# Query projection in an attention block: rope halves of four heads stacked in one tile, and spread to their rows by DMA

## The edit

The first chunk of the first group stays as it was. Every other chunk (nine of them) is projected in four stacked tiles: `n0` and `n1` hold the latent rows of two heads each, `rl` the first rope halves of all four heads, `rh` the second ones. The weights are laid out for this by strided copies. VectorE splits `n0` and `n1` into hi and lo and multiplies `rl` and `rh` by cos and by sin; GpSimd combines and makes the lo part, ScalarE the hi part, all on tiles of 128 rows. 24 DMAs per chunk move the parts inside SBUF to the rows of `q_hi` and `q_lo`. The tables of cos and sin become 128 rows high and are loaded later; a smaller table serves the first chunk. Some steps of the plan shift.

```diff
-HI_DELAY = 4
+HI_DELAY, LO_DELAY = 2, 3
-    q_first, q_then = (10, 13, 16, 18, 22, 25, 28, 30), (3, 5, 7, 9, 16, 19, 28, 30)
+    stacked_first = (("rl", 0, 10), ("rh", 0, 13), ("n0", 0, 16), ("n1", 0, 19),
+                     ("rl", 1, 22), ("rh", 1, 25), ("n0", 1, 28), ("n1", 1, 31))
+    stacked_then = (("rl", 0, 3), ("rh", 0, 5), ("n0", 0, 8), ("n1", 0, 12),
+                    ("rl", 1, 18), ("rh", 1, 20), ("n0", 1, 24), ("n1", 1, 29))
-    for i in range(HG):
-        put(i - 1, "q", 0, HG + i)
+    for at, kind in enumerate(("n0", "rl", "rh", "n1")):
+        put(at - 1, kind, 0, 1)
...
+            def move_pair(g, c, kind):
+                which = ("n0", "n1").index(kind)
+                part = slice(c * CH, (c + 1) * CH)
+                sp.wait_ge(n_hi_done, 2 * chunk(g, c) + which + 1)
+                for half in range(2):
+                    sp.dma_start(q_hi[g % 2][0:KVL, 2 * which + half, part].bitcast(F32),
+                                 n_hi[half * KVL:(half + 1) * KVL, :].bitcast(F32)).then_inc(n_hi_out, 16)
+                sp.wait_ge(side_free, dve_pieces(SEQ[kind, g, c]))
+                for half in range(2):
+                    sp.dma_start(q_lo[g % 2][0:KVL, 2 * which + half, part].bitcast(F32),
+                                 n_lo[half * KVL:(half + 1) * KVL, :].bitcast(F32)).then_inc(n_lo_out, 16)
+            def move_turned(g, c, q, tiles, ready, out):
+                part = slice(c * CH, (c + 1) * CH)
+                sp.wait_ge(ready, 2 * chunk(g, c) + 2)
+                for n, tile in enumerate(tiles):
+                    for j in range(HG):
+                        sp.dma_start(q[g % 2][KVL + n * HALF:KVL + (n + 1) * HALF, j, part].bitcast(F32),
+                                     turned[j * HALF:(j + 1) * HALF, tile, :]).then_inc(out, 16)
+            for k in range(N_CHUNKS):
+                g, c = divmod(k + 1, NCH)
+                if k == 0:
+                    move_pair(g, c, "n0")
+                    move_pair(g, c, "n1")
+                move_turned(g, c, q_hi, (1, 3), r_hi_done, r_hi_out)
+                if k > 0:
+                    move_pair(g, c, "n0")
+                move_turned(g, c, q_lo, (0, 2), r_lo_done, r_lo_out)
+                if k > 0:
+                    move_pair(g, c, "n1")
...
+            def combine(g, c):          # GpSimd
+                pool.wait_ge(side_free, dve_pieces(SEQ["rh", g, c]))
+                for n, (to, of, how) in enumerate(((0, 1, ALU.subtract), (2, 3, ALU.add))):
+                    nc.gpsimd.tensor_tensor(turned[:, to, :], turned[:, to, :], turned[:, of, :], how).then_inc(pair_done, 1)
+            def remainder(g, c):        # GpSimd
+                for n, (to, of) in enumerate(((0, 1), (2, 3))):
+                    pool.wait_ge(r_hi_done, 2 * k + n + 1)
+                    nc.gpsimd.tensor_tensor(turned[:, to, :].bitcast(F32R), turned[:, to, :], turned[:, of, :],
+                                            ALU.subtract).then_inc(r_lo_done, 1)
...
+            def round_turned(g, c):     # ScalarE
+                for n, (to, of) in enumerate(((1, 0), (3, 2))):
+                    act.wait_ge(pair_done, 2 * chunk(g, c) + n + 1)
+                    nc.scalar.activation(turned[:, to, :].bitcast(F32R), turned[:, of, :], ACT.Copy).then_inc(r_hi_done, 1)
...
+            def stacked(b, kind, g, c): # TensorE: three products of 512 columns, as before
+                first = {"n0": 0, "n1": P, "rl": 2 * P, "rh": 3 * P}[kind]
+                wh, wl = (w[:, (0 if g in (2, 4) else 1), first:first + P] for w in (wst_hi, wst_lo))
+                return three(b, wh, wl, slice(c * CH, (c + 1) * CH))
+            def wait_queries(g, c, pairs, halves, first, count):
+                if g == 0 and c == 0:
+                    pe.wait_ge(first, count)
+                else:
+                    pe.wait_ge(pairs, 64 * (chunk(g, c) + 1))
+                    pe.wait_ge(halves, 128 * (chunk(g, c) + 1))
...
+            def pair(b, kind, g, c):    # VectorE
+                n = 2 * chunk(g, c) + ("n0", "n1").index(kind)
+                if n == 0:
+                    dve.wait_ge(q_sum, NSW + HG)
+                else:
+                    dve.wait_ge(n_hi_out, 32 * n)
+                    dve.wait_ge(n_lo_out, 32 * n)
+                V.tensor_copy(n_hi, b[:, :]).then_inc(n_hi_done, 1)
+                dve.wait_ge(n_hi_done, n + 1)
+                V.tensor_tensor(n_lo, b[:, :], n_hi.bitcast(F32), ALU.subtract).then_inc(side_free, 1)
+            def turn(b, kind, g, c):    # VectorE
+                if kind == "rl" and k > 0:
+                    dve.wait_ge(r_hi_out, 128 * k)
+                    dve.wait_ge(r_lo_out, 128 * k)
+                with_cos, with_sin = (0, 3) if kind == "rl" else (2, 1)
+                V.tensor_tensor(turned[:, with_cos, :], b[:, :], tab_cos[:, part], ALU.mult)
+                V.tensor_tensor(turned[:, with_sin, :], b[:, :], tab_sin[:, part], ALU.mult).then_inc(side_free, 1)
```

## What the kernel has to compute

```python
q = (rmsnorm(h @ w_q_a) @ w_q_b)              # 20 heads x (192 + 64)
q_rope = q_rope * cos + rotate_half(q_rope) * sin     # rotate_half: [-x[32:], x[:32]]
k_rope = k_rope * cos + rotate_half(k_rope) * sin
scores = (q @ k.T) * 256 ** -0.5, causal
out = softmax(scores) @ v @ w_o
x = x + ga * out
x = x + gb * fp8_quantised_linear(layernorm(x) * (1 + cb) + sb)
```

## Where the time went without the edit

| | |
|---|---|
| median of 3 runs | 438.49 us (438.48 to 444.3) |
| profiled execution: its own time / its span | 439.51 us / 437.7 us |
| TensorE products busy | 398.2 us, 91% |
| VectorE / ScalarE / GpSimd busy | 352.8 / 237.3 / 191.3 us |
| shares of the chain that ended last | PE 75%, DVE 12%, issue 6%, ACT 4% |
| VectorE addition of two 128x512 tiles in SBUF, 350 to 400 us | 687 ns |
| a 256 KB store of the output, issue to landing | 2.3 us |

### One profiled run, no edit

How to read it: one execution, slowest core, us unless ns; L and a number is a source line. 1 busy time by engine, 2 the same in 40 slices (tenths; PEclk the granted TensorE clock), 3 DMA queues, 4 the chain that set the end, 5 groups by cost and what they waited for, 6 DMA issues and landing times.

```text
span 437.7 us, 9547 instructions
## 1 busy us (share of the span) xinstructions
PE 398.2 (91%) x3546; PEld 298.9 (68%) x3546; DVE 352.8 (81%) x816; ACT 237.3 (54%) x515; POOL 191.3 (44%) x156
## 2 busy tenths in 40 slices
PE   2987998999999999999999999999999999999713
PEld 2865875767777777777677777767776777777501
DVE  4577786878797898977888996898997788885677
ACT  1345444567785675766575767476767233343150
POOL 2256134046774599755275616266528011111202
PEclk9998999999999999999999999999999999999955
DMA  8960000000000000000000000000000200000002
GB/s 263 262 223 1 1 0 2 1 2 0 2 2 1 1 0 3 1 1 1 1 2 1 1 2 2 1 1 2 1 1 1 97 2 1 1 0 2 1 0 96
DMA packets 6463, 10.85 MB, mean 25 GB/s; under 512 B 657, under 2 KB 4338, under 8 KB 6418
## 3 DMA queue, kind: packets, MB, share of 16 engines
q1 hardware_dynamic: 5986, 9.66, 7.3%
q10 hardware_dynamic: 432, 0.59, 0.4%
HBM read 9.20 MB, written 1.05 MB: 23 GB/s over the span
## 4 chain that ended last, share of the span: by engine, by line
PE 75%; DVE 12%; issue 6%; ACT 4%; DMA 1%; POOL 1%; ACTq 0%; DVEq 0%; POOLq 0%
PE ps L959 10%; PE ps L836 10%; PE ps L931 9%; PE ps L934 8%; PE ps L932 8%; PE ps L933 8%; PE ps L847 4%; PE ps L969 4%; PE ps L815 2%; PE ps L936 2%; PE ps L817 2%; PE ps L816 2%; DVE rec L1258 2%; DVE row_part L1189 2%; DMA wmod<-in_wmod_dram 1%
## 5 line engine op out<-in xcount | busy, mean ns | idle before, releaser
L679 ACT ACTIVATE probs<-ps 128x512 f32<-128x512 f32 x180 | 106.7, 595 | 150.1 <-PE ps L934 111.2
L480 POOL TENSOR_TENSOR swapped<-swapped,tab_sin 64x512 f32<-64x512 f32 x32 | 41.7, 1304 | 112.0 <-ACT swapped L633 111.8
L1186 DVE CUSTOM_DVE_ANT_0 ps<-ps,mask 128x128 f32<-128x128 f32 (+3 forms) x160 | 77.8, 495 | 13.7 <-PE ps L836 12.5
L836 PE MATMUL ps<-k_hi,q_hi 128*128 128x512 f32 (+2 forms) x240 | 81.9, 391 | 3.4 <-ACT swapped L633 1.6
L931 PE MATMUL ps<-q_hi,k_hi 128*128 128x512 f32 x180 | 77.6, 431 | 0.0
L934 PE MATMUL ps<-shift,ones_r 128*128 128x512 f32 x180 | 71.3, 396 | 0.0
L933 PE MATMUL ps<-q_hi,k_lo 128*128 128x512 f32 x180 | 71.1, 395 | 0.0
L932 PE MATMUL ps<-q_lo,k_hi 128*128 128x512 f32 x180 | 71.1, 395 | 0.0
L1250 DVE TENSOR_TENSOR added<-added,probs 128x512 f32<-128x512 f32 x70 | 68.9, 985 | 1.1 <-DVE added L1250 0.5
L483 POOL TENSOR_TENSOR q_full<-q_full,swapped 64x512 f32<-64x512 f32 x40 | 57.0, 1426 | 28.2 <-DVE swapped L1156 20.3
L1258 DVE RECIPROCAL rec<-ps 128x128 f32<-128x128 f32 x40 | 38.2, 956 | 27.6 <-PE ps L969 27.1
(11 more groups left out here) (164 smaller groups left out, 537.9 us busy)
## 6 DMA issues: line engine op xcount, KB each, us to landing
wqT<-in_wqT_dram SPq DMA_DIRECT2D x5, 288.0 KB, 11.9
x<-in_x_dram SPq DMA_DIRECT2D x2, 512.0 KB, 5.5
x<-in_x_dram SPq DMA_DIRECT2D x1, 1024.0 KB, 5.2
out_dram<-oT SPq DMA_DIRECT2D x4, 256.0 KB, 2.3
wkT<-in_wkT_dram SPq DMA_DIRECT2D x5, 192.0 KB, 12.2
wo<-in_wo_dram SPq DMA_DIRECT2D x1, 640.0 KB, 16.3
wmod<-in_wmod_dram ACTq DMA_DIRECT2D x1, 512.0 KB, 6.5
wgate<-in_wgate_dram SPq DMA_DIRECT2D x1, 512.0 KB, 14.4
```

The lines of the kernel that those rows point to most:

```text
L679: nc.scalar.activation(probs[:, u % NP_, :], score_bank(u), ACT.Exp, scale=SCALE).then_inc(exp_done, 1)
L836: return nc.tensor.matmul(b[:, 0:wide], q_hi[g % 2][:, j, qt * P:(qt + 1) * P], k_hi[:, k0:k0 + wide], start=True, stop=True)
L1186: last = V.tensor_tensor_reduce(b[:, 0:w], b[:, 0:w], mask[:, CH - w:], 1.0, LOWEST, ALU.add, ALU.max, accum_out=dst)
```

## A guess before measuring

TensorE was taken as the nearly full bound; 3.0 us of swap waits and 1 us at the start, against about 1 us of new transfer waits, gave about 3 us faster, 435.5 us, 8 in 10 between 430 and 444.

## Timing with the edit

The edit cost 6.5% of the run time.

The changed kernel takes 469.81 us (468.34 to 472.45), the one before 441.08 us in the same comparison: ratio 1.0654, 95% interval 1.0547 to 1.0762. One kernel's executions spread by about 1%, and with them the granted clock (the share of its full speed that TensorE was given): seven of the kernel before, run beside the first experiments, took 437.96 to 439.27 us at a mean of 0.971 to 0.977, or 442.98 to 443.42 us at 0.965. The profiled execution of the changed kernel, the slowest of its four, has a span of 470.6 us against 437.7 us.

What follows compares the result with a forecast made beforehand.

Steps and rivals of the forecast that it cites:

- about 1 us of new waits for transfers: TensorE's new waits for the moved parts: about 1 us in all, set against the gains.
- The sum: Whole kernel: 3.0 us of swap waits and 1 us at the start, against about 1 us of new transfer waits.
- The way to the other side: VectorE stands 2 us per chunk for the pair tile, TensorE loses some 15 us; about 453 us; slower by over 2%: 0.14.
- the 88 us named for eight chunks: GpSimd's work per chunk falls from 16.7 to 5.7 us, some 88 us over eight chunks, off the critical path.
- some 10 us: VectorE's additions, 1.06 us each while GpSimd is busy: half the contention gone gives some 10 us back (estimate).
- TensorE's waits behind ScalarE's swap copies: Two ScalarE copies per head that hold a side bank are removed, ending TensorE waits of 1.6 and 1.4 us.
- The gain of 1 us at the start: First rotated chunk: VectorE about 3 us shorter where TensorE sometimes waits, less extra weight operations; 1 us gained.

## Afterwards

### Why the prediction was wrong

The prediction was 435.5 us, 430 to 444; 469.81 us was measured, with a chance of 0.14 given to slower by over 2%.

**The main cause.** Every chunk's 24 transfers go through one queue, which needs about 0.62 us to issue each, for 16 KB as for 128 KB. The last queries that the row maxima need are issued some 14 us after the queue's first issue of the chunk, and TensorE, which was full before, waits. With the same bytes in 12 transfers per chunk (they put rope halves into rows of other heads, so the scores are wrong, but the work is the same) the kernel took 446.06 us instead of 469.81; with all 24 transfers and a tile of its own for each pair of heads' latent rows, so that VectorE no longer waits for the pair before, it took 472.77 us, and 455.47 us once the queue also issued the remainders of the rope halves last. With a quarter of the bytes in six of the nine chunks and all 24 transfers, a single run still took 465.58 us.

**The step that failed: "about 1 us of new waits for transfers".** No working was given for it; the one transfer time at hand was a landing, 2.3 us for a 256 KB store, and the landings were as short as that (2.0 to 2.4 us). The time in the queue had no term: about 0.62 us per transfer, 15.1 us for the 24 of a chunk. TensorE's idle time rose by 20.2 us in place of that 1 us. The Trainium skill, DMA: Bandwidth & Descriptors, section "Issuing engines are not separate DMA queues", calls the time to initiate a DMA usually small relative to the DMA itself; here 0.62 us stands against 2.0 us of landing for one transfer, and 24 issues in a row against one landing.

**A second missing term: the clock.** The sum took TensorE's work as fixed. It rose from 398.2 to 410.9 us for the same 3546 products: where the engine had stood idle, the granted clock fell below full speed (0.82 on the mean in a stretch right after such a wait, and a 512-column product 460 ns instead of 394 ns where it was 0.85). That is 12.7 of the 32.9 us between the two profiled spans, another 0.6 us for each microsecond of new idle time. The rate is not fixed: with a tile for each pair and those remainders last, 10.6 us of new idle time (452.6 - 402.5 = 50.1 us in all) came with 4.3 us of longer products.

**The way to the other side was seen, with half the mechanism and half the price.** It said that 24 transfers share one queue, that VectorE would stand about 2 us per chunk for the pair tile, and put the time at about 453 us. VectorE did stand, 13.4 us in four waits. But giving each pair a tile of its own removed that wait and no time: TensorE then waited 14.6 us for the same transfers directly. The price lacked the issues that stand in the queue ahead of the parts that TensorE needs next, and the clock.

**What held.** TensorE was the bound and its products did not change in number. GpSimd's work fell from 191.3 to 96.5 us, 95 us against the 88 us named for eight chunks, and off the critical path. VectorE's additions ran faster with GpSimd quieter (778 instead of 985 ns, about 14 us in all, against some 10 us), so that VectorE's busy time rose by only 4.4 us. TensorE's waits behind ScalarE's swap copies, 3.0 us, went away. All of that was too small or off the path. The gain of 1 us at the start can't be told apart: from 30 to 75 us TensorE's idle time went from 5.2 to 7.8 us, with the 5.0 us wait for the first chunk's halves in it.

**What stays open.** The kernel with 12 transfers per chunk is still 1.0% above the one before (0.3 to 1.8%). TensorE waits 2.4 us in it for the first chunk's halves, 2.4 us for a tile of ScalarE and 3.3 us for VectorE's additions, waits that the kernel before does not have, and its products take 4.6 us more; how these hang together was not tested. Fewer transfers in a layout with the right scores were not tried either. Issuing part of the transfers from another engine's queue was not tried.

### What to carry to other kernels

Count transfers, not only bytes: a burst of small ones through one queue costs its issue times in series, and the last one's consumer waits for all of them. Put what is needed first at the head of the queue, and make one transfer of several where the layout allows. And where TensorE is the bound, price a new wait above its own length, since the clock may fall after it (here 12.7 us of longer products came with 20.2 us of new idle time).

### What the runs showed that I had not expected

The queue's time per transfer hardly depends on the bytes: 0.62 us for 64 KB (4.94 us for eight), 0.62 us for 16 KB (4.98 us for eight) and 0.62 us for 128 KB (1.23 us for two); two of 256 KB took 1.31 us. Some runs of transfers take longer, such as 5.95 us for eight of 64 KB and 1.99 us for two of 256 KB. Transfers inside SBUF beside TensorE did not slow its products: 394 ns at a DMA share of 0.37, as without transfers. And after a single wait of 3.3 us TensorE's clock was down: products of 512 columns took 0.63 us right behind it and 0.39 us some 5 us later, and the granted clock was 0.82 over 9 us in which TensorE was busy throughout.
